# Causal attention: a new order of maxima and small jobs, select on GpSimd in place of mask products, normalising on ScalarE

**Profiler page.** The page is one execution under the profiler, slowest core; times in us unless marked ns, Lnnn a source line. Parts: engine busy times, 40 slices in busy tenths (PEclk is TensorE's granted clock), DMA queues, the critical chain, the costliest instruction groups (busy, mean ns, idle before and its releaser), DMA issues. The chain is left out here.

```text
span 1862.5 us, 27357 instructions
## 1 busy us (share of the span) xinstructions
PE 1233.9 (66%) x9406; PEld 831.6 (45%) x9406; DVE 975.0 (52%) x2302; ACT 658.8 (35%) x1085; POOL 535.9 (29%) x593
## 2 busy tenths in 40 slices
PE   4526968778432393603799998998999984139370
PEld 2314948567332393602244443443444433139270
DVE  6864565556263141425777775776677715304151
ACT  4631222212100151301156654765666660014130
POOL 2434030131336405253024002402400003650616
PEclk8756978889655696855699999999999995559695
DMA  1359011110122132140000010001001002123213
GB/s 43 147 194 387 1 34 56 34 56 0 45 60 88 52 107 66 50 118 6 6 18 7 13 42 7 7 7 42 7 13 30 7 1 67 55 75 100 74 55 89
DMA packets 111653, 105.53 MB, mean 57 GB/s; under 512 B 9264, under 2 KB 95664, under 8 KB 110640
## 3 DMA queue, kind: packets, MB, share of 16 engines
q1 hardware_dynamic: 100224, 85.63, 14.3%
q0 software_dynamic: 8192, 16.79, 3.2%
q10 hardware_dynamic: 3120, 1.57, 0.3%
HBM read 49.17 MB, written 50.59 MB: 54 GB/s over the span
## 5 line engine op out<-in xcount | busy, mean ns | idle before, releaser
L1802 DVE TENSOR_REDUCE att_mx<-att_ps 128x1 f32<-128x512 f32 (+3 forms) x768 | 404.8, 555 | 159.5 <-PE att_ps L1695 111.8
L1576 ACT ACTIVATE att_prob<-att_ps 128x1024 f32<-128x1024 f32 (+3 forms) x384 | 300.2, 812 | 217.3 <-PE att_ps L1707 159.8
L1692 PE MATMUL att_ps<-att_kT,att_q1T 128*128 128x512 bf16 (+3 forms) x768 | 255.3, 345 | 33.5 <-DVE att_mx L1802 18.3
L1704 PE MATMUL att_ps<-att_q2T,att_kT 128*128 128x512 bf16 (+3 forms) x768 | 205.1, 332 | 3.1 <-ACT att_prob L1576 1.8
L968 POOL DMA_INDIRECT moe_fetched<-results,moe_fetch_i x128 | 129.5, 1012 | 244.6 <-DMA results<-moe_ys 206.8
L1234 DVE TENSOR_TENSOR moe_hid<-moe_gated,moe_ps_u 128x256 f32<-128x256 f32 (+1 forms) x128 | 62.2, 486 | 259.6 <-ACT moe_gated L1012 167.5
L1692 PEld LDWEIGHTS att_ps<-att_kT,att_q1T 128*128 128x128 bf16 x768 | 74.2, 98 | 232.8 <-DVE att_mx L1802 180.2
L1718 PE MATMUL att_pso<-att_prob,att_v 128*32 128x512 f32 (+3 forms) x1536 | 165.0, 502 | 0.3
L961 POOL DMA_INDIRECT slots<-moe_rows,moe_place_i x128 | 123.5, 965 | 78.4 <-DVE moe_place_i L1197 41.2
L1079 PE MATMUL moe_ps_g<-moe_xT_hi,expert_wg_hi 128*128 128x256 f32 (+1 forms) x128 | 49.4, 386 | 123.8 <-issue 75.1
L1471 POOL CAST att_qm_rows<-att_nm 128x32 bf16<-128x32 f32 x48 | 15.6, 325 | 387.3 <-DVE att_nm L1811 383.1
(11 more groups left out here) (274 smaller groups left out, 2497.5 us busy)
## 6 DMA issues: line engine op xcount, KB each, us to landing
slots<-fw_zeros SPq DMA_DIRECT2D x2, 5120.0 KB, 28.5
moe_xs<-slots SPq DMA_DIRECT2D x32, 320.0 KB
tok<-prep_tok SPq DMA_DIRECT2D x4, 1536.0 KB, 5.4
turned<-prep_tT SPq DMA_DIRECT2D x4, 1536.0 KB, 8.8
fw_tok<-tok SPq DMA_DIRECT2D x4, 1536.0 KB, 9.8
results<-moe_ys SPq DMA_DIRECT2D x32, 192.0 KB, 2.0
fw_Tkv<-turned SPq DMA_DIRECT2D x4, 1024.0 KB, 6.8
moe_xb<-x SPq DMA_DIRECT2D x8, 512.0 KB, 5.3
```

Source lines behind the costliest of these rows:

```text
L1576: nc.scalar.activation(prob[(2 * n + pair) % 4][:, :, 0:size], ps2[pair][:, :, 0:size], ACT.Exp, scale=SCORE_SCALE).then_inc(exp_done, 1)
L1692: last = nc.tensor.matmul(out[:, 0:size], q1T[t % 2][:, j * P:(j + 1) * P], kT[t][h][:, 512 * c:512 * c + size], start=True, stop=not diag ...
L1704: last = nc.tensor.matmul(ps2[pair][:, h, 0:size], kT[t][2 * pair + h][:, i * P:(i + 1) * P], q2T[t % 2][:, first:first + size], start=Tru ...
L1802: nc.vector.reduce_max(mx[:, c, j, h:h + 1], ps1[(n * QUAD + h) % 2][:, 0:size], AX.X).then_inc(max_done, 1)
```

**Old kernel.**

- time, median of 3 runs: 1866.49 us (1864.01 to 1868.07)
- time of the profiled execution: 1864.25 us
- its span: 1862.5 us
- mean granted TensorE clock: 0.802
- TensorE busy: 1233.9 us (66%)
- VectorE busy: 975.0 us (52%)
- ScalarE busy: 658.8 us (35%)
- GpSimd busy: 535.9 us (29%)

**Computes.**

```python
def _L0_attn_b_ref(x, Wq, bq, Wk, bk, Wv, bv, Wo, bo):      # 16 heads of 8
    Q, K, V = proj(Wq, bq), proj(Wk, bk), proj(Wv, bv)
    Q = _apply_rope(Q, cos, sin)
    K = _apply_rope(K, cos, sin)
    scores = jnp.einsum('bhqd,bhkd->bhqk', Q, K) * (1.0 / jnp.sqrt(jnp.asarray(hs, x.dtype)))
    causal = jnp.tril(jnp.ones((T, T), dtype=bool))
    scores = jnp.where(causal, scores, jnp.asarray(-10000000000.0, x.dtype))
    att = jax.nn.softmax(scores, axis=-1)
    y = jnp.einsum('bhqk,bhkd->bhqd', att, V)
    y = y.transpose(0, 2, 1, 3).reshape(B, T, H)
    return jnp.einsum('bth,oh->bto', y, Wo) + bo
...
    x = x + _L0_attn_b_ref(_layernorm(x, axis=-1), ...)
```

**Change tried.** The order in which the 12 chunks of maxima are taken is another, and so are the places of the small jobs. The mask products of the exponential path are gone; instead GpSimd zeroes the probabilities above the diagonal in each 128 x 2 x 128 block after the exponential, with `affine_select`, and the value products of those steps wait for it. The normalising of x (8 tiles a batch) moves from GpSimd to ScalarE, which computes rstd * x + shift, with the shift from GpSimd; and GpSimd's rotations and splits are cut into pieces between the selects.

```diff
--- before.py
+++ after.py
@@ -1275,6 +1275,7 @@
         mv = sb("mv", [P, TILES, 2])
         vareps = sb("vareps", [P, TILES])
         rstd = sb("rstd", [P, TILES])
+        shift = sb("shift", [P, TILES])
         xn = sb("xn", [P, TILES, D])
         xT = sb("xT", [P, SEQ])
         qkv = sb("qkv", [P, TILES, 3 * D])
@@ -1313,12 +1314,14 @@
         misc_full, misc_free = sem("misc_full"), sem("misc_free")
         s1_done, max_done, quad_max, max_stacked = sem("s1_done"), sem("max_done"), sem("quad_max"), sem("max_stacked")
         s2_done, exp_done, pv_done, o_copied, out_done = sem("s2_done"), sem("exp_done"), sem("pv_done"), sem("o_copied"), sem("out_done")
+        cleared, rstd_done = sem("cleared"), sem("rstd_done")
 
         QUADS = HEADS // QUAD
 
 
-        MAX_STEPS = [(j, c) for j in range(TILES) for c in range(1 + (j >= 4))]
+        MAX_STEPS = [(1, 0), (2, 0), (4, 0), (3, 0), (5, 0), (6, 1), (6, 0), (7, 0), (7, 1), (0, 0), (4, 1), (5, 1)]
         EXP_STEPS = [(c, i) for c in range(2) for i in range(4 * c + 4)]
+        DIAGONAL = [n for n, (c, i) in enumerate(EXP_STEPS) if i >= 4 * c]
         STEPS = len(MAX_STEPS)
         assert len(EXP_STEPS) == STEPS
 
@@ -1328,10 +1331,11 @@
 
 
         LEAD = 4
-        COMMON = {(1, "end"): "o1", (5, "end"): "k", (6, "end"): "q1", (7, "end"): "o0", (10, "end"): "q2"}
-        PREP = {(3, "mid"): "x0", (4, "mid"): "x1", (6, "mid"): "qk0", (7, "mid"): "qk1", (8, "mid"): "qk2", (9, "mid"): "qk3"}
-        VALUES = {(2, "mid"): "v0", (3, "mid"): "v1"}
-        OUTPUT = {(2, "end"): "y0", (3, "mid"): "y1", (3, "end"): "out0", (4, "mid"): "out1"}
+        COMMON = {(1, "end"): "o1", (5, "end"): "o0", (10, "end"): "q2"}
+        KEYS = [{(2, "mid"): "k", (3, "mid"): "q1"}, {(2, "mid"): "k", (2, "end"): "q1"}, {(5, "mid"): "k", (6, "end"): "q1"}, {(2, "mid"): "k", (2, "end"): "q1"}]
+        PREP = {(4, "mid"): "x0", (4, "end"): "x1", (5, "mid"): "qk0", (6, "mid"): "qk1", (7, "mid"): "qk2", (8, "mid"): "qk3"}
+        VALUES = {(5, "mid"): "v0", (6, "mid"): "v1"}
+        OUTPUT = {(2, "end"): "y0", (3, "end"): "y1", (4, "mid"): "out0", (5, "mid"): "out1"}
         IN_ORDER = lambda place: (place[0], place[1] == "end")
 
         class Slot:
@@ -1340,7 +1344,7 @@
             def __init__(self, b, t, start, first=False, prep=False, output=False, last=False):
                 self.b, self.t, self.G, self.start, self.first, self.prep, self.output = b, t, b * QUADS + t, start, first, prep, output
                 self.more1, self.more2 = not (last and t == QUADS - 1), not (last and t >= QUADS - 2)
-                places = {**COMMON, **(PREP if prep else {}), **(VALUES if t == QUADS - 1 and not last else {}), **(OUTPUT if output else {})}
+                places = {**COMMON, **KEYS[t], **(PREP if prep else {}), **(VALUES if t == QUADS - 1 and not last else {}), **(OUTPUT if output else {})}
                 absent = (["o1"] if first else []) + ([] if self.more2 else ["k", "q1"]) + ([] if self.more1 else ["q2"])
                 self.uses = {place: places[place] for place in sorted(places, key=IN_ORDER) if places[place] not in absent}
 
@@ -1408,7 +1412,7 @@
             place_keys(first_slot.count("k"), 2)
             with sp.Fori(0, BATCH - 1) as b:
 
-                wait(sp, xn_done, b + 1)
+                wait(sp, xn_done, 2 * b + 2)
                 sp.dma_start(xb[:], batch(x_in, b + 1)).then_inc(x_loaded, 16)
                 for S in batch_slots(b):
                     if S.output:
@@ -1452,10 +1456,15 @@
                 nc.gpsimd.tensor_scalar(vareps[:], mv[:, :, 1], LN_EPS, None, ALU.add)
                 pool.drain()
                 nc.gpsimd.tensor_tensor(rstd[:], vareps[:], negh[:], ALU.pow)
+                nc.gpsimd.tensor_scalar(shift[:], mv[:, :, 0], -1.0, None, ALU.mult)
                 pool.drain()
-                for j in range(TILES):
-                    last = nc.gpsimd.tensor_scalar(xn[:, j], xb[:, j], mv[:, j, 0:1], rstd[:, j:j + 1], ALU.subtract, ALU.mult)
-                last.then_inc(xn_done, 1)
+                nc.gpsimd.tensor_tensor(shift[:], shift[:], rstd[:], ALU.mult).then_inc(rstd_done, 1)
+
+            def clear_future(G, n, pair):
+
+                wait(pool, exp_done, G * (2 * STEPS) + (2 * n + pair) + 1 + BUFFERS)
+                block = prob[(2 * n + pair) % 4][:, :, 0:P]
+                nc.gpsimd.affine_select(block, block, [[0, 2], [1, P]], ALU.is_ge, 0.0, base=0, channel_multiplier=-1).then_inc(cleared, 1)
 
             def copy_queries(G, t):
 
@@ -1481,26 +1490,38 @@
                 nc.gpsimd.tensor_tensor(res[:], res[:], bo[:].unsqueeze(1).broadcast_to([P, TILES, D]), ALU.add).then_inc(res_biased, 1)
 
             def slot(S):
-                if S.prep:
-                    rsqrt(S.b + 1)
-                if S.more2:
-                    if S.t == 2:
-
-                        wait(pool, q_stacked, S.b + 2)
-
-                    wait(pool, misc_full, S.start)
-                    copy_queries(S.G + 2, (S.t + 2) % QUADS)
-                if S.more1:
-                    stack_maxima(S.G + 1, (S.t + 1) % QUADS)
-                if S.prep:
-                    wait(pool, misc_free, 1 + S.count("qk3") + 1)
-                    for k, done in ((0, q_split), (1, k_split)):
-                        rotate(nc.gpsimd, k)
-                        for n in range(3):
-                            last = split(nc.gpsimd, k, n)
-                        last.then_inc(done, 1)
-                if S.t == 1:
-                    add_output_bias(S.b)
+                next_batch = S.t == 2 and S.more2
+                for n in range(STEPS):
+                    if n in DIAGONAL:
+                        clear_future(S.G, n, 0)
+                        clear_future(S.G, n, 1)
+                    if S.prep and n == 1:
+                        rsqrt(S.b + 1)
+                    if S.more2 and n == 5:
+                        if S.t == 2:
+
+                            wait(pool, q_stacked, S.b + 2)
+
+                        wait(pool, misc_full, S.start)
+                        copy_queries(S.G + 2, (S.t + 2) % QUADS)
+                    if S.t == 1 and n == 4:
+                        add_output_bias(S.b)
+                    if S.more1 and n == 7:
+                        stack_maxima(S.G + 1, (S.t + 1) % QUADS)
+                    if S.prep and n == 9:
+                        wait(pool, misc_free, 1 + S.count("qk3") + 1)
+                        rotate(nc.gpsimd, 0)
+                    if S.prep and n > 9:
+                        split(nc.gpsimd, 0, n - 10)
+                    if next_batch and n == 0:
+                        split(nc.gpsimd, 0, 2).then_inc(q_split, 1)
+                    if next_batch and n == 1:
+                        rotate(nc.gpsimd, 1)
+                        split(nc.gpsimd, 1, 0)
+                    if next_batch and n == 2:
+                        split(nc.gpsimd, 1, 1)
+                    if next_batch and n == 3:
+                        split(nc.gpsimd, 1, 2).then_inc(k_split, 1)
 
             rsqrt(0)
             pool.wait_ge(misc_free, 1 + first_count("qk3") + 1)
@@ -1537,6 +1558,12 @@
                 act.wait_ge(misc_full, count + 1)
                 nc.scalar.activation(kT_all[:], psm_b, ACT.Copy).then_inc(misc_free, 1)
 
+            def normalize(batch, half):
+                act.wait_ge(rstd_done, batch + 1)
+                for j in range(4 * half, 4 * half + 4):
+                    last = nc.scalar.activation(xn[:, j], xb[:, j], ACT.Identity, bias=shift[:, j:j + 1], scale=rstd[:, j:j + 1])
+                last.then_inc(xn_done, 1)
+
             def evacuate(use, count, t, G):
                 if use == "k":
                     keys_from_misc(count, G + 2)
@@ -1592,19 +1619,23 @@
                     if (n, "mid") in S.uses:
                         evacuate(S.uses[n, "mid"], S.count(S.uses[n, "mid"]), S.t, S.G)
 
-                    if S.t == 2 and S.more2 and n == 2:
+                    if S.prep and n in (2, 3):
+                        normalize(S.b + 1, n - 2)
+                    if S.t == 2 and S.more2 and n == 1:
                         act.wait_ge(q_copied, S.G + 2)
                         act.wait_ge(q_split, S.b + 2)
                         stack_queries(0)
                         stack_queries(1)
-                    if S.t == 2 and S.more2 and n == 3:
+                    if S.t == 2 and S.more2 and n == 2:
                         stack_queries(2).then_inc(q_stacked, 1)
+                    if S.t == 2 and S.more2 and n == 4:
                         act.wait_ge(k_split, S.b + 2)
                         stack_keys(0)
-                    if S.t == 2 and S.more2 and n == 4:
                         stack_keys(1)
                         stack_keys(2).then_inc(k_stacked, 1)
 
+            normalize(0, 0)
+            normalize(0, 1)
             for use in ("x0", "x1"):
                 evacuate(use, first_count(use), 0, 0)
```

(15 more changed lines are left out.)

**Outcome.** About level: a run takes 0.42% more time than it did.

The changed kernel takes 1873.02 us (median of 14 runs, 1865.98 to 1879.76) against 1864.92 us of the kernel before on the same chip (14 runs). The ratio is 1.0042, with a 95% interval of 1.0029 to 1.0056: 8 us slower, where 41 us less were forecast. The profiled execution took 1872.93 us, its span is 1871.2 us and its mean granted clock 0.802, as before.

What follows compares the result with a forecast made beforehand. The prediction took TensorE to bound the attention stage. It summed 18 us for masks, 16 for evening and 13 for normalising, less 6 for late selects, to 41 us saved: 1825 us, range 1793 to 1854.

Steps and rivals of the forecast that it cites:

- That TensorE sets the pace, since it is busy 29.24 of 30 us: Attention stage: TensorE bounds a steady stretch at full clock, against 21.67 us busy for VectorE and 22.48 for ScalarE.
- 28 us of mask products, of which 18 count: Exponential path: 512 mask products at 0.055 us leave TensorE's queue; 18 us gained, as VectorE bounds some steps.
- Evening gives 16 us: Attention slots: wide maxima beside narrow exponentials and small transposes gain about 1 us a slot, 16 us.
- 13 us from normalising on ScalarE: Batch preparation: ScalarE normalises in under half GpSimd's time; 3 us a batch with the clock, 4 us at the start.
- The clock of 0.71: Later batches: near GpSimd's normalising, said to hold TensorE up to 2.6 us, the clock falls to 0.71.
- 6 us for late selects: Between exponential and value product: 256 GpSimd selects of 0.5 to 0.9 us, behind rotations and splits, cost 6 us.

**Why the prediction was wrong.**

The kernel became 8 us slower (ratio 1.0042, 1.0029 to 1.0056) and was forecast 41 us faster. The main cause is the new order of the maxima among the steps, together with the new places of the small jobs: it was to gain 16 us and costs time. With that order alone put into the old kernel, the attention loop (from the first to the last stacking of maxima, 584.7 us) went to 594.3 us and the kernel to a ratio of 1.0036 (1.0023 to 1.0050). New order, new places and normalising on ScalarE together cost 11.1 us of the loop (masks on TensorE as before, no selects). The selects cost another 8.0 us, and the missing mask products give back only 5.2. By the ratios of whole kernels, order, places and normalising cost 3.6 us (1.1 to 6.0) and the selects about 7 (two ratios from two chips), so which of the two costs is the larger is open; that each is a cost is not.

**That TensorE sets the pace, since it is busy 29.24 of 30 us.** This step failed, and the pricing of the mask products and of the new order leaned on it. The busy time of TensorE is made of overlapping records, in which waits of a few hundred ns vanish. The page of before had a sign of it: the weight loads of the maxima sat idle 232.8 us, 180.2 of them until VectorE freed a bank.

```profile
L1692 PEld LDWEIGHTS att_ps<-att_kT,att_q1T 128*128 128x128 bf16 x768 | 74.2, 98 | 232.8 <-DVE att_mx L1802 180.2
```

With VectorE's maxima in the old kernel taken over every second column, and nothing taken off TensorE, these 180.2 us fell to 124.6 and the loop became 20.6 us shorter (ratio 0.9863).

**28 us of mask products, of which 18 count.** The queue time was read rightly (0.05 us each), the share that counts was not. Leaving the products out saved 4.5 us of the loop in the old kernel and 5.2 in the new; TensorE's waits for VectorE rose from 10.7 to 22.9 us in the old. A step of the loop with wide maxima takes 3.06 us with masks and 3.05 without. VectorE's width hides part of them, not all: in the slots that neither prepare the next batch nor stack its keys, their absence is mostly worth 0.5 us a slot with the full width and 0.9 with half, of the 1.8 us that the 32 products of a slot have in the queue. What hides the other half is open.

**Evening gives 16 us.** The order alone cost 9.6. The error is to add up the load of each engine over the steps, when a step takes about the longest of its engines. The old order had wide maxima (2.7 us of VectorE) in the steps with value and score products of 512 columns, where both ran at once: such a step took 3.28 us, and with narrow maxima in their place it still took 2.86. The new order sets more of the wide maxima into the steps with narrower value products, one of which then lasts 2.83 in place of 2.39 us. Of the twelve steps of a slot three became shorter, by 0.1 to 0.4 us each, seven longer, by 0.1 to 0.4 us each, and two stayed: 1.1 us more in sum. The places of the small jobs change the sign: with the new places the old order was 3.2 us worse still, 601.8 against 598.6 us. So order and places are one thing, and why the new places suit the old order so badly was not followed further. That the cost of 11.1 us hangs on VectorE's width is not shown either. With maxima over every second column the same pair of kernels stood 3.7 us the other way, but some 11 of the 14.8 us of that swing lie in the slots with the normalising and with the stacking of the keys, and GpSimd's normalising holds TensorE there for 9.2 us in the old kernel with half the width, in place of 4.8. In the slots without either, the new order and places still cost 0.3 and 1.3 us each, where they cost 0.5 and 1.3 with the full width.

**13 us from normalising on ScalarE.** The mechanism held in part: one tile takes 485 ns against 797, the way from the first statistics to the first stacking of maxima fell from 79.4 to 76.6 us, and the wait of 4.8 us for it is gone. At the start it is 2.8 us in place of 4. In the later batches, the slot that prepares the next batch is 1.5 and 2.8 us shorter and once 0.1 longer, with all the other edits in it; about half of what was counted. No run moves the normalising alone, so its share of this is not shown. The clock of 0.71 that was laid to it has another cause: it fell behind a standstill of 3.26 us that the profile puts down to no other engine, and the changed kernel has the same standstill, 3.22 us, with 0.71 behind it again. Only once, in the batch before, did a wait of 2.6 us for the normalising have a clock of 0.72 behind it, and that one is gone.

```profile
1281.57 0.39 PE L1692 MATMUL att_ps<-att_kT,att_q1T 128*128 128x512 bf16 x1 [3.26 <-issue]
```

**6 us for late selects.** A select takes 409 ns, less than the 0.5 to 0.9 us estimated. Yet they cost 8.0 us of the loop, by another way than the one named: the value products wait 4.6 us for them in all, and the slots without other work for GpSimd are 36.7 us with selects and without; but the selects stand between the pieces of the splits of the next batch on GpSimd and push those back. ScalarE stacks the keys later, and the key transposes, which the change had moved half a step up, hold all of TensorE behind them for 2.82 us, after which the granted clock was 0.69 and 0.75. By the Trainium skill ("TensorE: Matmul & The Clock Gate", What's actually happening) the throttled clock is the default and activity releases it; the trace agrees, in that the clock fell right behind the standstill, was back at 0.99 in the work that followed, and stayed at 1.00 where the standstill was 1.60 us. With the key transposes back at the end of the step (and one pair of output transposes later), selects in place, the loop took 590.7 us, the same as with no selects at all (590.6).

The sum as measured, on the loop: +11.1 for order, places and normalising, -5.2 for the masks, +8.0 for the selects, 13.8 us in all (each is rounded). Ahead of it 2.8 us come back, and the unchanged code before the attention stage happened to take 2.3 us less in the profiled execution, so that the spans differ by 8.7. The medians of whole kernels are 8 us apart (5.4 to 10.4 by the interval of the ratio), a little less than the 11.0 us that loop and way to it show in one execution each.

**What to carry to other kernels.**

An in-order engine that is busy 97% by overlapping records may still wait for its partner in every step; before pricing work taken off it, look at the idle time of its weight loads and make the partner's work smaller once to see whether the loop follows. Where two engines go step by step through few buffers, count the longest engine of each step, not the sum over steps: here, narrowing the work of one in a step where the other is full gave back 0.1 to 0.4 us, and widening it where the other is not full cost as much in more steps. A transposition that waits for other engines is best put late in an in-order queue; the queue behind it pays for half a step too early. And when most of a change is moved at once, put its parts into the old kernel one by one: the order alone showed its sign, and only the run with the old order in the new places showed that the two do not add up.

**What the runs showed of the hardware.**

A select of 128 x 256 f32 on GpSimd, in place, took 409 ns, on the same engine where a subtraction over 128 x 512 took 1308 ns. A standstill of 2.82 us of TensorE was followed by a granted clock of 0.69 and then 0.75 over 6 us each, and one of 1.60 us by none (1.00 over 32 us around it). The length alone does not tell, though: in the kernel before one of 1.72 us was followed by 0.72 over the next 6 us, and in the changed kernel one of 1.99 us by 1.00. VectorE's maximum over 256 of 512 columns, every second one, took 423 ns, as long as over 256 neighbouring ones (422 ns). And the same code ahead of the attention stage ended up to 10 us apart in profiles of different runs.
